# Another order of one period in a graph kernel: low parts of v on VectorE, edge weights on ScalarE, squares turned behind the second products, unlike blocks of TensorE put together

## The chip, the cores and the metric

One core of one Trainium2 chip. The metric is the device time of one execution in microseconds (us); the kernel before took 564.96 us (median of 3 runs, 564.11 to 565.2). The engines are TensorE (PE; its weight loads, PEld, are listed apart), VectorE (DVE), ScalarE (ACT), GpSimd (POOL) and SyncE (SP), which issues all DMAs here.

## The reference, cut to what matters

128 graphs of 128 nodes with 256 features; adj is dense with zeros, b1 and b2 are biases, gamma and beta those of the inner normalisation. Both convolutions share H, Dn and Be.

```python
H  = (adj != 0)                       # [n, node, edge]
w  = adj[:, 0, :]                     # edge weights: the first row
Dn = 1 / einsum('nce,ne->nc', H, w)   # 0 where the sum isn't positive
Be = 1 / H.sum(axis=1)
conv(x, W, b) = Dn * (H @ (Be * (H.T @ (x @ W.T)))) + b
h = relu(conv(x, W1, b1))             # 512 hidden features
h = (h - mean(h)) * rsqrt(var(h) + 1e-5) * gamma + beta
y = conv(h, W2, b2) + x
out = layernorm(x + y)                # no scale, eps 1e-5
```

## The kernel before, in words

**Work of a group.** Four graphs make a group (G4 = 4), so there are 32; `grp(k, off)` numbers them, two to each turn k of a hardware loop. `over_groups` (L228) writes groups 0 and 1 out, loops over 2 to 27 and writes 28 to 31 out, on each engine. All engines run one program each, and semaphores alone join them. Products in fp32r are split in high and low parts (`_hi`, `_lo`): the high part is a copy rounded to fp32r on ACT, the low part the difference, and a product is the sum of three.

For a group g the steps are: `incidence` (L631, DVE) makes H in bf16; `turn_incidence` (L898, PE) transposes it, ACT copies it twice (L501, L507); `sums` (L909, PE) makes node and edge sums in 24 columns of PSUM; `inverses` (L639, DVE) are four small instructions, a reduction of PSUM (`sums8`), `safe` (a maximum), `inv` (reciprocal) and `d_inv` (L650, reads two SBUF tensors); SP writes d_inv to DRAM and reads it back on all partitions (L266); `weigh_edges` (L363, POOL) scales H^T by inv; `square_incidence` (L930, PE) makes S = H Be H^T; `scale_at` (L653, DVE) multiplies it by Dn into `at_sb`; `make_u` (L944, PE, two blocks db in fp32) applies it to x, `u_high` and `u_low` split the result. In the next period `hidden` (L955, PE, four blocks of six products over 512 columns, alternating between two PSUM banks) makes the hidden layer, `h_block` (L481, ACT) applies bias and relu, `h_high` (L489, ACT) and `h_low` (L673, DVE) split it in two halves, and `square` (L496, ACT), `add_pair` (L372, POOL) and `add_squares` (L379, POOL) sum its squares over blocks into `sq_all`. `second` (L995, PE, four graphs b of twelve products) multiplies by W2 into `ps_v`, one bank for each graph, whose column 256 is the sum of h. `turn_squares` (L980, PE) transposes sq_all and `sum_squares` (L680, DVE) reduces it to `q_sum`.

In the period after that: `h_variance` (L686, DVE) makes h_mean, mean_sq, h_raw, h_var; `h_scale` (L388, POOL) the power -1/2; `v_rows` (L703, DVE, halves q of two graphs each) v; `v_high` (L519, ACT) and `low_v` (L355, POOL) split it; `mix` (L1017, PE) applies at to v, its third term of the three reads v_lo; `z_rows` (L714, DVE) adds `xb_sb` (`residual`, L335, POOL: x + b2/2), `z_moments` and `z_variances` (DVE), `z_scale` (L394, POOL) and `z_shifts` (L737, DVE) make the last normalisation, and `normalise` (L531, ACT, four instructions) applies it; SP stores.

**Order within a period** (written by hand; g is the group in `hidden`, g-1 the one in `mix`):
- PE (L1145): sums g+2, hidden 0, 1, edge squares g+1, hidden 2, 3, mix 0, 1, u block 0 of g+1, a first part of second 0, u block 1, more of second 0, mix 2, 3, turn of incidence g+3, rest of second 0, second 1, 2, turn of squares, second 3. Only sums, edge squares, the u blocks and the two turns are not fp32r.
- DVE (L852): h_variance, inverses g+2, incidence g+3, v_rows 0, 1, scale_at g+1, h_low 0, z_rows 0, z_moments 0, h_low 1, z_rows 1, z_moments 1, z_variances, u_low 0, 1, sum_squares, z_shifts.
- ACT (L599): h_block 0, 1, v_high 0, h_high 0, v_high 1, h_block 2, 3, h_high 1, both squares, copies of the turned incidence, u_high, at_high, normalise of g-1.
- POOL (L449): h_scale, edge_columns (L342, a small copy), weigh_edges g+2, residual 0, low_v 0, 1, residual 1, add_pair 0, 1, add_squares, z_scale, low_at g+1 (L348, `at_lo`).
- SP (L296): adj of g+4, store of g-2, d_inv of g+2, x of g+2.

`ps_adj` holds, one after another, the turned incidence, the sums, the edge squares and the turned squares; `adj_bank` (L238) and `turned_bank` (L242) choose other banks for the first groups.

Of the kernel before, what the change touches and what calls it, by code (L numbers as in the profile page):

```python
# [4 lines left out]
F32 = mybir.dt.float32  # L5
# [6 lines left out]
P = 128  # L12
# [4 lines left out]
def hypergraph_block(nc, x, adj, w1, b1, gamma, beta, w2, b2, out):  # L17
# [11 lines left out]
    with ctx:  # L29
# [85 lines left out]

        ps_hid = [ctx.enter_context(nc.psum_tensor(f"hid{i}", [P, 512], F32)) for i in range(2)]
# [83 lines left out]
        v_lo_half_ready = sem("v_lo_half_ready")  # L200
# [41 lines left out]
        def turned_bank(k, off):  # L242

            return ps_y if isinstance(k, int) and grp(k, off) == 0 else ps_adj
# [76 lines left out]
        def _(pool):  # L321
# [33 lines left out]
            def low_v(k, off, q):  # L355
                g, n = grp(k, off), 2 * grp(k, off) + q
                rows = slice(2 * q, 2 * q + 2)
                wait(pool, v_hi_ready, n + 1)
                wait(pool, y_done, G4 * (g - 1) + 2 * q + 2)
                nc.gpsimd.tensor_tensor(v_lo[:, rows], v_sb[:, rows], v_hi[:, rows].bitcast(F32), ALU.subtract  # L360
                                        ).then_inc(v_lo_ready, 1)

# [86 lines left out]
            def iteration(k, off, first, last):  # L449
# [12 lines left out]
                low_v(k, off - 1, 0)  # L462
                low_v(k, off - 1, 1)
# [5 lines left out]
                if not last:  # L469
                    low_at(k, off + 1)  # L470
# [9 lines left out]
        def _(act):  # L480
# [20 lines left out]
            def copy_inc_t_bf(k, off):  # L501
# [3 lines left out]
                nc.scalar.activation(inc_t_bf[:, :, :], adj_bank(k, off)[:, 0:256].bitcast(BF16), ACT.Copy)  # L505

            def copy_inc_t(k, off):  # L507
                g = grp(k, off)
                wait(act, s_done, g - 1)
                nc.scalar.activation(inc_t[:, off % 2], adj_bank(k, off)[:, 0:256].bitcast(BF16), ACT.Copy  # L510
# [14 lines left out]
            def u_high(k, off, db):  # L525
# [3 lines left out]
                nc.scalar.activation(u_hi[:, db], u_bank(k, off, db), ACT.Copy).then_inc(u_hi_ready, 1)  # L529

# [55 lines left out]
            def last_iteration(k, off):  # L586
                h_block(k, off, 0)
# [11 lines left out]
            def iteration(k, off, first, last):  # L599
# [3 lines left out]
                if last:  # L603
                    last_iteration(k, off)
                    return
                h_block(k, off, 0)
# [8 lines left out]
                square(k, off, 1)  # L615
                if exists(k, off + 3):
# [584 lines left out]
```

## Time and profile before

| | |
|---|---|
| profiled execution: its own time, its span | 565.05 us, 562.9 us |
| mean granted clock of TensorE | 0.993 |
| busy: PE, DVE, ACT, POOL | 546.0, 460.6, 390.2, 493.3 us |
| L677 h_lo, DVE, 128x1024, 64 times | mean 1725 ns |
| L360 v_lo, POOL, 128x512, 61 times | mean 1770 ns |
| L368 edge_inc, POOL, 31 times | mean 1044 ns |
| L665 at_sb, L636 inc_bf, L719 z_sb, DVE | mean 1086, 460, 688 ns |
| L642 sums8, L645 safe, L648 inv, L650 d_inv, DVE | mean 183, 197, 203, 189 ns |
| L740 z_shift, DVE, 128x4, 31 times | mean 1204 ns |

A row of a timeline gives the start in us from the span's start, the duration, and how many instructions were merged ("x4"). Products of PE overlap: what one costs is the distance from its start to the next one's. On the other engines too an instruction starts some 0.05 to 0.1 us before the one ahead of it ends.

### The profile page before, as it was taken

The numbers are of one execution on the slowest core, as the hardware profiler recorded it, in microseconds if no ns is written. First come the engines' busy times: TensorE is split into PE (matmuls) and PEld (weight loads), VectorE is DVE, ScalarE is ACT, GpSimd is POOL, SyncE is SP. The second block draws the span as 40 slices with busy tenths as digits, with TensorE's granted clock in tenths as the row PEclk, the third lists the DMA queues.
The fourth block names the chain that finished last, engine by engine and source line by source line (L and its number), as shares of the span: only waits on it lengthen the run. The fifth ranks groups of instructions, "written<-read, shape, count | busy, mean of one in ns | idle before, by whom it ended". The sixth has DMA issues, their size and how long they took to land. (4 is left out here: it accounts for less than half of the span.)

```text
span 562.9 us, 13325 instructions
## 1 busy us (share of the span) xinstructions
PE 546.0 (97%) x4016; PEld 498.7 (89%) x4016; DVE 460.6 (82%) x987; ACT 390.2 (69%) x612; POOL 493.3 (88%) x434
## 2 busy tenths in 40 slices
PE   8899999999999999999999999999999999999983
PEld 7789999899999999999999999999999999999962
DVE  3978888888888888888888888888888888887865
ACT  4756678677668776667877766877676777676661
POOL 3689999999999999999999999999999999998862
PEclk9999999999999999999999999999999999999997
DMA  8133244233234322333323323423323332232112
GB/s 250 45 77 109 81 114 112 57 101 103 75 112 112 84 84 93 95 91 112 105 63 102 104 75 112 112 69 83 109 88 99 112 92 76 76 94 58 39 37 75
DMA packets 60744, 51.85 MB, mean 92 GB/s; under 512 B 6452, under 2 KB 56376, under 8 KB 60728
## 3 DMA queue, kind: packets, MB, share of 16 engines
q1 hardware_dynamic: 60728, 51.65, 31.8%
q8 instruction: 8, 0.13, 0.1%
q14 instruction: 8, 0.07, 0.0%
HBM read 34.80 MB, written 16.84 MB: 92 GB/s over the span
## 5 line engine op out<-in xcount | busy, mean ns | idle before, releaser
L1012 PE MATMUL ps_v<-w_hi,h_hi 128*128 128x258 f32 x512 | 141.2, 298 | 0.3 <-ACT h_hi L494 0.3
L536 ACT ACTIVATE out_sb<-z_sb,z_shift,z_rstd 128x256 f32<-128x256 f32 x124 | 64.5, 590 | 103.6 <-DVE z_shift L740 103.6
L1012 PE MATMUL ps_v<-w_lo,h_hi 128*128 128x256 f32 x512 | 133.2, 282 | 0.0
L376 POOL TENSOR_TENSOR sq_pair<-h_sq 128x512 f32<-128x512 f32 x64 | 109.6, 1731 | 9.3 <-ACT h_sq L499 8.9
L677 DVE TENSOR_TENSOR h_lo<-h_sb,h_hi 128x1024 fp32r<-128x1024 f32 x64 | 110.4, 1725 | 4.2 <-ACT h_hi L494 1.8
L360 POOL TENSOR_TENSOR v_lo<-v_sb,v_hi 128x512 fp32r<-128x512 f32 x61 | 106.8, 1770 | 1.3 <-ACT v_hi L523 1.3
L976 PE MATMUL hid<-u_hi,w_hi 128*128 128x512 f32 x256 | 107.0, 418 | 0.4 <-ACT h_sb L486 0.4
L1012 PE MATMUL ps_v<-w_hi,h_lo 128*128 128x258 f32 x512 | 105.9, 288 | 0.5 <-DVE h_lo L677 0.5
L976 PE MATMUL hid<-u_hi,w_lo 128*128 128x512 f32 x256 | 100.9, 394 | 0.0
L1012 PEld LDWEIGHTS ps_v<-w_hi,h_hi 128*128 128x128 f32 x512 | 97.5, 190 | 0.8 <-ACT h_hi L494 0.5
L1012 PEld LDWEIGHTS ps_v<-w_lo,h_hi 128*128 128x128 f32 x512 | 96.9, 189 | 0.0
L486 ACT ACTIVATE h_sb<-hid,b_col 128x512 f32<-128x512 f32 x128 | 85.0, 679 | 16.1 <-PE hid L976 16.0
L339 POOL TENSOR_TENSOR xb_sb<-x_sb,b_half 128x512 f32<-128x512 f32 x64 | 82.8, 1295 | 0.0
L976 PE MATMUL hid<-u_lo,w_hi 128*128 128x512 f32 x256 | 80.6, 396 | 0.0
L1012 PEld LDWEIGHTS ps_v<-w_hi,h_lo 128*128 128x128 f32 x512 | 78.7, 189 | 0.7 <-DVE h_lo L677 0.7
L494 ACT ACTIVATE h_hi<-h_sb 128x1024 fp32r<-128x1024 f32 x64 | 67.4, 1053 | 1.0
L391 POOL TENSOR_TENSOR h_rstd<-h_var,minus_half 128x4 f32<-128x4 f32 (+1 forms) x33 | 37.9, 1150 | 34.3 <-DVE h_var L700 34.3
L719 DVE SCALAR_TENSOR_TENSOR z_sb<-xb_sb,ps_y 128x512 f32<-128x512 f32 x64 | 44.0, 688 | 27.8 <-PE ps_y L1032 26.2
L950 PE MATMUL hid<-at_sb,x_sb 128*128 128x128 f32 x496 | 65.4, 275 | 0.3 <-DVE at_sb L665 0.3
L499 ACT ACTIVATE h_sq<-h_sb 128x1024 f32<-128x1024 f32 x64 | 63.9, 1043 | 0.0
L950 PEld LDWEIGHTS hid<-at_sb,x_sb 128*128 128x128 f32 x496 | 60.8, 192 | 0.5 <-DVE at_sb L665 0.5
L711 DVE SCALAR_TENSOR_TENSOR v_sb<-ps_v,h_rstd,t_all 128x256 f32<-128x256 f32 x128 | 53.2, 477 | 7.3 <-POOL h_rstd L391 6.2
(132 smaller groups left out, 1078.3 us busy)
## 6 DMA issues: line engine op xcount, KB each, us to landing
x_sb<-in_x SPq DMA_DIRECT2D x32, 512.0 KB, 3.6
out<-out_sb SPq DMA_DIRECT2D x31, 512.0 KB, 3.4
adj_sb<-in_adj SPq DMA_DIRECT2D x32, 256.0 KB, 3.7
d_inv_all<-d_inv_rows SPq DMA_DIRECT2D x30, 256.0 KB, 3.6
w_rows<-in_L_gnn_W SPq DMA_DIRECT2D x2, 512.0 KB, 5.2
out<-out_sb SPq DMA_DIRECT2D x2, 256.0 KB, 2.1
d_inv_rows<-d_inv SPq DMA_DIRECT2D x30, 2.0 KB, 3.4
gamma_all<-in_L_gnn_gamma SPq DMA_DIRECT2D x1, 256.0 KB, 8.0
```

What stands on the lines that cost most here:

```text
L339: nc.gpsimd.tensor_tensor(xb_sb[:, p, 2 * q:2 * q + 2], x_sb[:, p, 2 * q:2 * q + 2], b2_half[:, :, :], ALU.add).then_inc(xb_ready, 1)
L360: nc.gpsimd.tensor_tensor(v_lo[:, rows], v_sb[:, rows], v_hi[:, rows].bitcast(F32), ALU.subtract).then_inc(v_lo_ready, 1)
L376: nc.gpsimd.tensor_tensor(sq_pair[:, i], h_sq[:, 2 * i], h_sq[:, 2 * i + 1], ALU.add).then_inc(pair_ready, 1)
L486: nc.scalar.activation(h_sb[:, hb], ps_hid[hb % 2][:, :], ACT.Relu, bias=b1_col[:, hb:hb + 1]).then_inc(h_ready, 1)
L494: nc.scalar.activation(h_hi[:, two], h_sb[:, two], ACT.Copy).then_inc(h_hi_ready, 1)
L499: nc.scalar.activation(h_sq[:, two], h_sb[:, two], ACT.Square).then_inc(sq_ready, 1)
L536: nc.scalar.activation(out_sb[:, p, b], z_sb[:, b], ACT.Identity, scale=z_rstd[:, b:b + 1], bias=z_shift[:, b:b + 1]).then_inc(out_ready, 1)
L677: nc.vector.tensor_tensor(h_lo[:, two], h_sb[:, two], h_hi[:, two].bitcast(F32), ALU.subtract).then_inc(h_lo_ready, 1)
L711: nc.vector.scalar_tensor_tensor(v_sb[:, b], ps_v[:, b, 0:d_in], h_rstd[:, b:b + 1], t_all[:, :], ALU.mult, ALU.add).then_inc(v_ready, 1)
L950: last = nc.tensor.matmul(u_bank(k, off, db)[:, j * P:(j + 1) * P], x_sb[:, p, j, db * P:(db + 1) * P], at_sb[:, p, j], start=True, stop=True)
L976: last = nc.tensor.matmul(acc[:, :], w[:, db, cols], u[:, db], start=(i == 0), stop=(i == len(terms) - 1))
L1012: last = nc.tensor.matmul(ps_v[:, b, 0:n], h[:, hb, nodes_b], w[:, hb, 0:n], start=(piece == 0 and i == 0), stop=(piece == 2 and i == 1))
```

## The change

It moves work between engines and reorders all four programs:
- `low_v` goes from POOL to DVE, in two halves, and `low_v_half` (L828) goes away; `weigh_edges` goes from POOL to ACT in the periods, as four instructions of 128x128 with `inv` as a scale by partition.
- PE: turn of squares, sums and edge squares stand together around the period's border; u block 0, turn of incidence, u block 1 stand together; hidden 0 to 3 follow each other, and of second 0 only the first part stands ahead of mix 2, 3.
- Banks: the sums go to `ps_y`, the turned squares to the last 128 columns of the four banks of `ps_v`.
- DVE: `sum_squares` and what was `h_variance`, now two functions, begin a period; incidence and scale_at come ahead of v_rows 0, the inverses between v_rows 0 and 1.
- ACT: `normalise` of g-2 begins a period instead of ending the one before; `v_high` 1 comes behind h_block 2.
- POOL: h_scale, edge_columns, residual 0, 1, add_pair 0, 1, add_squares, z_scale, low_at.

```diff
@@ banks
-        def adj_bank(k, off):
+        def turned_inc(k, off):
             return ps_y if isinstance(k, int) and grp(k, off) == 1 else ps_adj
+        def sums_bank(k, off):
+            return ps_adj if isinstance(k, int) and grp(k, off) == 0 else ps_y
+        def turned_squares(k, off):
+            if isinstance(k, int) and grp(k, off) == GROUPS - 1:
+                return ps_adj[:, :].rearrange("p (j i) -> p j i", i=P)
+            return ps_v[:, :, 512 - P:512]
@@ POOL, iteration
-                if exists(k, off + 2):
-                    weigh_edges(k, off + 2)
                 residual(k, off, 0)
-                low_v(k, off - 1, 0)
-                low_v(k, off - 1, 1)
                 residual(k, off, 1)
@@ ACT
+            def weigh_edges(k, off):
...
+                for j in range(G4):
+                    last = nc.scalar.activation(edge_inc[:, p, j], inc_t[:, p, j], ACT.Copy, scale=inv[:, j:j + 1])
+                last.then_inc(edge_inc_ready, 1)
@@ ACT, iteration
+                if not (isinstance(k, int) and grp(k, off) < 2):
+                    normalise(k, off - 2)
                 h_block(k, off, 0)
                 h_block(k, off, 1)
                 v_high(k, off - 1, 0)
                 h_high(k, off, 0)
+                h_block(k, off, 2)
                 v_high(k, off - 1, 1)
-                h_block(k, off, 2)
                 h_block(k, off, 3)
                 h_high(k, off, 1)
                 square(k, off, 0)
                 square(k, off, 1)
+                u_high(k, off + 1, 0)
                 if exists(k, off + 3):
                     copy_inc_t_bf(k, off + 3)
-                for db in range(DB):
-                    u_high(k, off + 1, db)
-                if exists(k, off + 3):
                     copy_inc_t(k, off + 3)
-                if not last:
-                    at_high(k, off + 1)
-                normalise(k, off - 1)
+                u_high(k, off + 1, 1)
+                if exists(k, off + 2):
+                    weigh_edges(k, off + 2)
+                at_high(k, off + 1)
@@ DVE, iteration
-                h_variance(k, off - 1, (0, 1))
+                sum_squares(k, off - 1)
+                h_means(k, off - 1, (0, 1))
+                h_variances(k, off - 1, (0, 1))
+                if exists(k, off + 3):
+                    incidence(k, off + 3)
+                scale_at(k, off + 1)
+                v_rows(k, off - 1, 0)
                 if exists(k, off + 2):
                     inverses(k, off + 2)
-                if exists(k, off + 3):
-                    incidence(k, off + 3)
-                v_rows(k, off - 1, 0)
                 v_rows(k, off - 1, 1)
-                if not last:
-                    scale_at(k, off + 1)
+                low_v(k, off - 1, 0)
                 h_low(k, off, 0)
                 z_rows(k, off - 1, 0)
+                low_v(k, off - 1, 1)
+                h_low(k, off, 1)
                 z_moments(k, off - 1, 0)
-                h_low(k, off, 1)
                 z_rows(k, off - 1, 1)
+                u_low(k, off + 1, 0)
                 z_moments(k, off - 1, 1)
                 z_variances(k, off - 1, 0)
                 z_variances(k, off - 1, 1)
-                if not last:
-                    u_low(k, off + 1, 0)
-                    u_low(k, off + 1, 1)
-                sum_squares(k, off)
+                u_low(k, off + 1, 1)
                 z_shifts(k, off - 1)
@@ PE, mix
+                    if b == 0 and exists(k, off + 3):
+                        wait(pe, sums_read, g + 4)
@@ PE, iteration
                 if exists(k, off + 2):
                     sums(k, off + 2)
-                hidden(k, off, 0)
-                hidden(k, off, 1)
-                if not last:
-                    square_incidence(k, off + 1)
-                hidden(k, off, 2)
-                hidden(k, off, 3)
+                square_incidence(k, off + 1)
+                for hb in range(HB):
+                    hidden(k, off, hb)
                 mix(k, off - 1, 0)
                 mix(k, off - 1, 1)
-                if not last:
-                    make_u(k, off + 1, 0)
+                make_u(k, off + 1, 0)
+                if exists(k, off + 3):
+                    turn_incidence(k, off + 3)
+                make_u(k, off + 1, 1)
                 second(k, off, 0, (0,))
-                if not last:
-                    make_u(k, off + 1, 1)
-                second(k, off, 0, (1,))
                 mix(k, off - 1, 2)
                 mix(k, off - 1, 3)
-                if exists(k, off + 3):
-                    turn_incidence(k, off + 3)
-                second(k, off, 0, (2,))
+                second(k, off, 0, (1, 2))
                 second(k, off, 1)
                 second(k, off, 2)
+                second(k, off, 3)
                 turn_squares(k, off)
-                second(k, off, 3)
```

The waits follow the new banks and places (`sums` waits for z_ready, `square_incidence` for inc_t_ready; in the first periods the turns of incidence 2 and 3 wait for at_ready of 2). The last iteration takes `low_v` on DVE in both halves, behind v_rows.

## Rows read from the trace of the kernel before

**Rows 1.** Section 1 of the page: busy us (share of the span) xinstructions.
```profile
PE 546.0 (97%) x4016; PEld 498.7 (89%) x4016; DVE 460.6 (82%) x987; ACT 390.2 (69%) x612; POOL 493.3 (88%) x434
```

**Rows 2.** Timeline of PE: start us, us, engine, line, operation, out<-in, form, count.
```profile
34.12 0.24 PE L924 MATMUL ps_adj<-count_w,inc_bf 128*128 128x3 bf16 x4
...
265.87 0.65 PE L992 MATMUL ps_adj<-ident,sq_all 128*128 128x128 f32 x4
...
267.81 0.26 PE L924 MATMUL ps_adj<-count_w,inc_bf 128*128 128x3 bf16 x4
...
268.02 0.48 PE L976 MATMUL hid<-u_hi,w_hi 128*128 128x512 f32 x1
268.34 0.40 PE L976 MATMUL hid<-u_hi,w_lo 128*128 128x512 f32 x1
...
270.91 1.05 PE L940 MATMUL ps_adj<-edge_inc,inc_t 128*128 128x128 f32 x8
271.72 0.48 PE L976 MATMUL hid<-u_hi,w_hi 128*128 128x512 f32 x1
...
274.60 0.28 PE L1032 MATMUL ps_y<-v_hi,at_hi 128*128 128x256 f32 x1
...
533.51 0.40 PE L976 MATMUL hid<-u_hi,w_hi 128*128 128x512 f32 x1
```

**Rows 3.** The waits of the weight loads: total us, times, longest.
```profile
PEld ps_adj L992 <- POOL sq_all L385: 4.7, 17, 0.8
```

**Rows 4.** Timeline of DVE in one period.
```profile
260.28 1.75 DVE L677 TENSOR_TENSOR h_lo<-h_sb,h_hi 128x1024 fp32r<-128x1024 f32 x1
...
266.56 0.69 DVE L683 TENSOR_REDUCE q_sum<-ps_adj 128x4 f32<-128x512 f32 x1 [0.94 <-PE ps_adj L992]
267.17 1.25 DVE L740 SCALAR_TENSOR_TENSOR z_shift<-z_mv,z_rstd 128x4 f32<-128x4 f32 x1
268.34 0.15 DVE L690 TENSOR_SCALAR h_mean<-ps_v 128x4 f32<-128x4 f32 x1
...
269.12 0.17 DVE L700 TENSOR_SCALAR h_var<-h_raw 128x4 f32<-128x4 f32 x1
...
270.62 0.49 DVE L711 SCALAR_TENSOR_TENSOR v_sb<-ps_v,h_rstd,t_all 128x256 f32<-128x256 f32 x1
```

**Rows 5.** Timeline of POOL in the same period.
```profile
260.91 3.52 POOL L376 TENSOR_TENSOR sq_pair<-h_sq 128x512 f32<-128x512 f32 x2
264.51 1.30 POOL L385 TENSOR_TENSOR sq_all<-sq_pair 128x512 f32<-128x512 f32 x1
...
267.11 1.29 POOL L352 TENSOR_TENSOR at_lo<-at_sb,at_hi 128x512 fp32r<-128x512 f32 x1
269.43 1.16 POOL L391 TENSOR_TENSOR h_rstd<-h_var,minus_half 128x4 f32<-128x4 f32 x1 [1.03 <-DVE h_var L700]
...
270.56 1.04 POOL L368 TENSOR_TENSOR edge_inc<-inc_t,inv 128x512 f32<-128x512 f32 x1
271.56 1.30 POOL L339 TENSOR_TENSOR xb_sb<-x_sb,b_half 128x512 f32<-128x512 f32 x1
```

**Rows 6.** Timeline of DVE in the first and the last group.
```profile
30.07 1.01 DVE L650 SCALAR_TENSOR_TENSOR d_inv<-sums,inv 128x4 f32<-128x4 f32 x1
...
539.40 0.69 DVE L832 TENSOR_TENSOR v_lo<-v_sb,v_hi 128x512 fp32r<-128x512 f32 x1 [1.56 <-ACT v_hi L523]
540.01 1.22 DVE L677 TENSOR_TENSOR h_lo<-h_sb,h_hi 128x1024 fp32r<-128x1024 f32 x1
```

**Rows 7.** Timeline of POOL in the first group.
```profile
29.77 1.28 POOL L385 TENSOR_TENSOR sq_all<-sq_pair 128x512 f32<-128x512 f32 x1
```

**Rows 8.** Groups by line on ACT: busy us, mean ns, idle before.
```profile
L536 ACT ACTIVATE out_sb<-z_sb,z_shift,z_rstd 128x256 f32<-128x256 f32 x124 | 64.5, 590 | 103.6 <-DVE z_shift L740 103.6
...
L549 ACT ACTIVATE edge_w<-ps_v 128x128 f32<-128x128 f32 x1 | 0.3, 286 | 0.0
```

**Rows 9.** Timeline of ACT: both squares of one group.
```profile
276.48 1.99 ACT L499 ACTIVATE h_sq<-h_sb 128x1024 f32<-128x1024 f32 x2
```

More of the change, by code:

```diff
@@ L353, in low_at @@
                                         ).then_inc(at_lo_ready, 1)
[L355 to L361, printed above, removed]
             def weigh_edges(k, off):
@@ L689, in h_variance @@
                 wait(dve, v_done, G4 * g + 2 * halves[-1] + 2)
+                wait(dve, sq_turned, g + 1)
                 nc.vector.tensor_scalar(h_mean[:, cols], ps_v[:, cols, d_in], 1.0 / d_hid, None, ALU.mult
@@ L705, in v_rows @@
                 wait(dve, h_rstd_ready, 2 * g + q + 1)
-                if isinstance(k, int) and g == GROUPS - 1 and q == 1:
-                    dve.wait_ge(v_lo_half_ready, 1)
-                else:
-                    wait(dve, v_lo_ready, 2 * (g - 1) + q + 1)
+                wait(dve, v_lo_ready, 2 * (g - 1) + q + 1)
                 for b in (2 * q, 2 * q + 1):
@@ L900, in turn_incidence @@
                 wait(pe, inc_ready, g + 1)
-                wait(pe, at_ready, g - 1)
-                if isinstance(k, int) and g == 2:
-                    pe.wait_ge(u_lo_ready, 2)
+                if isinstance(k, int) and g in (2, 3):
+                    pe.wait_ge(at_ready, 2)
+                    wait(pe, inc_t_ready, g)
+                else:
+                    wait(pe, at_ready, g - 1)
                 for j in range(G4):
-                    last = nc.tensor.transpose(adj_bank(k, off)[:, j * 64:(j + 1) * 64].bitcast(BF16), inc_bf[:, j],
+                    last = nc.tensor.transpose(turned_inc(k, off)[:, j * 64:(j + 1) * 64].bitcast(BF16), inc_bf[:, j],
                                                ident_bf[:, :])
@@ L909, in sums @@
             def sums(k, off):
-                g, bank = grp(k, off), adj_bank(k, off)
+                g, bank = grp(k, off), sums_bank(k, off)
                 wait(pe, inc_t_ready, g + 1)
-                if not (isinstance(k, int) and g == 3):
-                    wait(pe, q_summed, g - 2)
+                if isinstance(k, int) and g == 3:
+                    pe.wait_ge(t_ready, 1)
+                elif isinstance(k, int) and g == 2:
+                    pe.wait_ge(sums_read, 2)
+                elif not (isinstance(k, int) and g < 2):
+                    wait(pe, z_ready, 2 * (g - 3))
                 if isinstance(k, int) and g < 4:
@@ L982, in turn_squares @@
                 wait(pe, sq_all_ready, g + 1)
-                if isinstance(k, int) and g == 0:
-                    pe.wait_ge(t_ready, 1)
-                elif exists(k, off + 3):
-                    wait(pe, inc_t_ready, g + 4)
-                elif exists(k, off + 1):
-                    wait(pe, at_ready, g + 2)
-                else:
-                    wait(pe, q_summed, g)
+                if not exists(k, off + 1):
+                    wait(pe, at_ready, g + 1)
+                turned = turned_squares(k, off)
                 for j in range(G4):
-                    last = nc.tensor.transpose(turned_bank(k, off)[:, j * P:(j + 1) * P], sq_all[:, j * P:(j + 1) * P], ident[:, :])
+                    last = nc.tensor.transpose(turned[:, j], sq_all[:, j * P:(j + 1) * P], ident[:, :])
                 last.then_inc(sq_turned, 1)
@@ L1007, in second @@
                             wait(pe, h_hi_ready, 2 * g + piece + 1)
-                        if piece != 1:
-                            wait(pe, h_lo_ready, 2 * g + (piece + 2) // 2)
                     for i, (h, w, hb) in enumerate(terms[piece]):
+                        if b == 0 and h is h_lo and hb % 2 == 0:
+                            wait(pe, h_lo_ready, 2 * g + hb // 2 + 1)
                         n = WIDE if w is w2_hi else d_in
@@ L1027, in mix @@
                     if b % 2 == 0 and i == len(terms) - 1:
-                        if isinstance(k, int) and g == GROUPS - 2 and q == 1:
-                            pe.wait_ge(v_lo_half_ready, 1)
-                        else:
-                            wait(pe, v_lo_ready, 2 * g + q + 1)
+                        wait(pe, v_lo_ready, 2 * g + q + 1)
                     last = nc.tensor.matmul(ps_y[:, (b % 2) * d_in:(b % 2 + 1) * d_in], a[:, p, b], v[:, b],
```

74 lines of the change are left out of this document (39 added, 35 removed).

## The prediction

> **What bounds the kernel now.** I read the page's busy times first: TensorE (PE) is busy 97% of the span, VectorE (DVE) 82%, GpSimd (POOL) 88%, ScalarE (ACT) 69% [rows 1]. PE alone could be the bound, so the next view is its timeline. There one period, a group of four graphs, takes (533.51 - 34.12) / 30 = 16.65 us [rows 2], and its products follow each other nearly without a gap. The reader is to see two kinds of loss in it. The first fp32r product behind a block of another kind (bf16 or fp32) holds PE for 0.32 us, from 268.02 to 268.34, where the twelve products of hidden 0 and 1 (2.89 us in all) leave (2.89 - 0.32) / 11 = 0.234 us for each other one [rows 2]. So a return from such a block costs 0.09 us, and there are six a period: sums, edge squares, two u blocks, the turn of incidence, the turn of squares. The second loss is the wait of that last turn for sq_all, 4.7 us over 17 times, some 0.13 us a period spread over all 30 [rows 3].
>
> **What the change does to PE.** The six blocks become two runs: turn of squares, sums, edge squares; then u, turn of incidence, u. Four returns less give -0.35 us; a little for the changes inside a run, for which I take +0.03 (between 0 and 0.09 each, near zero since sums follow the second product without a gap); the sq_all wait goes if POOL is in time (-0.13). PE alone would then need 16.65 - 0.45 = 16.2 to 16.25 us; I take 16.25. That is -12 us over 30 periods, if nothing else is late.
>
> **What it does to the others**, in costs per period. POOL loses two v_lo and the edge weights, some 4.6 us; it is not near its limit any more. DVE gains two v_lo: each 0.69 us, 0.61 to the next instruction [rows 6]. ACT gains four products of 128x128 with a pointer for scale. A bound from below is 0.29 us each, a plain copy of that shape, and from above 0.59, a 256-wide one with two pointers [rows 8]: 1.1 to 2.4 us, likelier 1.2 to 1.5. ACT waits 103.6 us in all on z_shift [rows 8], 3.3 a period, which covers either end; without that cover it would cost its whole length. The Trainium skill (ScalarE: Activation LUTs, What ACT_TABLE_LOAD costs) gives such an instruction 186 + 93 + 0.833 x 128 = 386 ns, 93 of them overlapped, so about 1.25 us for four: an estimate by that page inside the same bounds. The queue of SP gets d_inv some 3 us later, at about 6 us of a period; its two transfers end well before the at_sb of the next period that reads them, so I cost that at nothing.
>
> **What becomes late.** Squares are now turned at the end of a period, so q_sum, which was read a whole second product ahead, starts the chain to v. Let S be the start of the turn of squares and D the start of q_sum. From the trace D is at least S + 0.69 (265.87 to 266.56) [rows 2, 4]. The chain: q_sum 0.61, mean to h_var 0.78, POOL starts h_rstd 0.31 later, at D + 1.70 [rows 4, 5]; v_rows of the first half 1.19 after that, at D + 2.89 [rows 4, 5]. Incidence and at_sb fit ahead of it. Then, on DVE: two v rows 0.79 (four take 1.66 [rows 4]), the four small instructions of the inverses, 0.9 (means of 0.18 to 0.20 in the table, and the steps between them), two v rows 0.79, v_lo 0.69. Undisturbed, v_lo of the first half would be there at D + 6.1. PE wants it at S + 0.41 + 0.02 + 0.21 + 0.82 for the first run, 2 x 2.88 - 0.09 for hidden 0 to 3, 0.24 for the first two terms of mix: S + 7.4 [rows 2]. With D = S + 0.9 there is 0.4 us to spare.
>
> **The step that decides.** It is not undisturbed. An instruction of DVE that reads two SBUF operands stands still while a POOL product is under way: d_inv, whose mean is 0.19 us (the table in the section on the profile), took 1.01 us at 30.07 and ended with POOL's sq_all at 31.05 [rows 6, 7]; z_shift takes 1.25 us for 128x4 and ends with at_lo in the same way [rows 4, 5]; h_lo takes 1.75 instead of 1.22 [rows 4, 6]. Today d_inv runs beside the small pow of POOL and is free. In the new order the inverses stand between the two halves of v rows, and POOL, which no longer has edge weights there, is in the two residual additions just then: the first starts 1.13 us behind the start of h_rstd (269.43 to 270.56), D + 2.83, the second ends two times 1.28 later, at D + 5.4 [rows 5]. d_inv comes to its turn at about D + 4.5, in the second addition, and is held for some 0.9 us; in-order DVE holds the second half of v rows behind it, and behind them v_lo, h_lo and z rows. v_lo reaches PE at D + 5.38 + 0.79 + 0.69 + 0.05 = D + 6.91. PE then needs 16.25 - 7.38 = 8.87 us to the next S, so a period is at least 0.69 + 6.91 + 8.87 = 16.47 us, and more if D is later than S + 0.69.
>
> D is later, by a second loop. From D + 5.38 DVE runs v rows 0.79, v_lo 0.61, h_lo 1.14, z rows 0.61, v_lo 0.61 and starts the second h_lo at D + 9.14, which ends at D + 10.36 (costs without conflict [rows 6], z rows by the same overlap). POOL's first pair of squares is ready before that and waits for it, as at 260.91, where h_lo of 260.28 ended at 262.03. From the end of h_lo to the start of sq_all 264.51 - 262.03 = 2.48, from there to at_lo 2.60, to DVE's next 1.23 (267.11 to 268.34) [rows 4, 5]: the next D comes 16.67 us behind this one. Other periods have up to 0.09 more ahead of the additions (the small copy and the pow vary), so I take 16.72. The Trainium skill (SBUF — State Buffer, Who interferes with whom) says that a tensor_scalar in a two-port mode contends too; by that rule `safe`, at D + 4.0, waits for the end of the first addition and pushes the second by about 0.1 us, and the period would be 16.8. No row here shows it in this place.
>
> **The sum.** 16.72 against 16.65 is +0.07 us in each of 29 periods: +2.0. The one without inverses (g = 30) runs at 16.25: -0.4. The prologue may lose 0.2 (the third turn of incidence now waits for at_sb) and the last iteration gain as much; both occur once. Against the profiled execution's own 565.05 us that is 566.7; the median shown is 564.96, so nothing is to be added. I round to 567. The bounds: the loop is a sum of some dozen steps read to 0.01 us, and the same step differs by 0.02 to 0.09 between periods; 16.60 and 16.86 us a period give 563.2 and 570.7.
>
> **Rivals.**
> (a) d_inv isn't held, or v_lo is in time all the same: PE stays the bound at 16.25 us, 565.05 - 12 = 553 us. For it: all other slacks that I worked out are positive (v_lo 0.4, first h block 0.2, sq_all 1.3 us). Against it: the three held instructions of rows 4 and 6, and that d_inv lies in the middle of the second addition, not at an edge. It decides if the hold is under 0.4 us.
> (b) The loss moves on: if DVE is another 0.5 us late, POOL's first pair (ready some 3.4 us behind the end of hidden 3: 1.88 to the squares, 1.04 for the first, 0.4 for the v_hi moved ahead [rows 2, 9]) starts ahead of the second h_lo, which then waits 1.3 us for it, and the second pair for h_lo. That costs 0.2 us more a period: 16.95 us, 565.05 + 29 x 0.3 = 573 to 575 us. For it: the two are 0.5 us apart. Against it: h_lo comes first as I work it out.
> (c) The change doesn't do on PE what it says: runs of unlike blocks pay at each change inside what they save behind. Then PE needs 16.25 + 0.3 = 16.55 us; without the hold that is 562 us, with it 16.7 to 16.9 and part of the main case. Nothing in the rows speaks for it.
>
> **How the numbers follow.** Main case 0.58, (a) 0.25, (b) 0.10, (c) or a part of the hold, 555 to 563 us, 0.07. A measurement tells about 0.2% from no change, 1.1 us: 563.9 to 566.1 counts as the same. Of the main case I put a tenth below, 0.16 of the whole within, the rest above. Faster: 0.25 + 0.07 + 0.06 = 0.38; same 0.16; slower 0.36 + 0.10 = 0.46. The cases have both signs, so the likeliest one's own range is 563 to 571 us; the range for all has to reach down to (a) and stops short of (b): 552 to 571.5.
>
> **What would show it.** In the profile after: products behind other blocks with 0.32 us to the next only twice a period; d_inv with a mean near 1 us instead of 0.19; PE waiting for v_lo on DVE ahead of the third term of mix by some 0.2 to 0.4 us in nearly every period; h_lo's first half at 1.2 us, and POOL's pairs long instead. A period of 16.25 us and a short d_inv would refute the step that decides; a period above 16.9 would mean another stall that I haven't seen, ahead of hidden 2 (ACT behind the four normalising instructions, now first in its program) being the place to look.

## The result, and the profile after

The changed kernel takes 569.11 us (median of 4 runs, 568.74 to 569.53) where the kernel before takes 564.54 (4 runs beside it, 563.54 to 565.20): ratio 1.0083, 95% interval 1.0064 to 1.0101. It is slower, by 4.6 us; 567.0 was forecast. The profiled execution takes 568.93 us with a span of 567.1, against 565.05 and 562.9 before; its mean granted clock of TensorE is 0.995, so the clock is no part of the difference.

The page's first section, to be held beside [rows 1] (busy us, share of the span, instructions):

```profile
PE 546.8 (96%) x4016; PEld 501.3 (88%) x4016; DVE 482.1 (85%) x1048; ACT 421.1 (74%) x728; POOL 349.2 (62%) x344
```

GpSimd (POOL) went from 88% to 62%, and ScalarE (ACT), which took over the edge weights, is busy 31 us more, as intended; both have room. TensorE (PE) is as busy as before in a longer span, so it waits for something new. The view of the waits (total us, times, longest us) names it, where [rows 3] named sq_all:

```profile
ACT out_sb L536 <- DVE z_shift L743: 84.3, 31, 5.9
...
PEld ps_y L1039 <- DVE v_lo L835: 9.3, 29, 0.6
```

In each of 29 periods PE's weight load stands 0.32 us for v_lo of VectorE (DVE). The reader should not take the larger number of ACT for a cause: ACT has time to spare, PE has none. The group view (busy us, mean ns | idle before) says what DVE does instead:

```profile
L652 DVE SCALAR_TENSOR_TENSOR d_inv<-sums,inv 128x4 f32<-128x4 f32 x32 | 28.1, 877 | 1.1
...
L647 DVE TENSOR_SCALAR safe<-sums 128x8 f32<-128x8 f32 x32 | 12.2, 381 | 1.1
```

d_inv, four numbers a partition, takes 877 ns on average instead of 189, and safe 381 instead of 197. One period of DVE shows where (start, length):

```profile
271.36 0.69 DVE L685 TENSOR_REDUCE q_sum<-ps_v 128x4 f32<-128x512 f32 x1
...
275.35 0.40 DVE L647 TENSOR_SCALAR safe<-sums 128x8 f32<-128x8 f32 x1
...
276.02 0.98 DVE L652 SCALAR_TENSOR_TENSOR d_inv<-sums,inv 128x4 f32<-128x4 f32 x1
276.93 0.86 DVE L714 SCALAR_TENSOR_TENSOR v_sb<-ps_v,h_rstd,t_all 128x256 f32<-128x256 f32 x2
277.71 0.67 DVE L835 TENSOR_TENSOR v_lo<-v_sb,v_hi 128x512 fp32r<-128x512 f32 x1
278.31 1.21 DVE L679 TENSOR_TENSOR h_lo<-h_sb,h_hi 128x1024 fp32r<-128x1024 f32 x1
```

and POOL beside it:

```profile
273.06 1.25 POOL L388 TENSOR_TENSOR h_rstd<-h_var,minus_half 128x4 f32<-128x4 f32 x1 [1.66 <-DVE h_var L706]
...
274.42 2.56 POOL L344 TENSOR_TENSOR xb_sb<-x_sb,b_half 128x512 f32<-128x512 f32 x2
```

The second residual addition (xb_sb) ends at 274.42 + 2.56 = 276.98, and d_inv, begun at 276.02, ends at 277.00. safe ends with the first addition in the same way (275.70 and 275.75). Behind d_inv stand the second half of v and v_lo, which ends at 278.38. PE in the same stretch:

```profile
270.73 0.60 PE L1002 MATMUL ps_v<-ident,sq_all 128*128 128x128 f32 x4
271.16 0.24 PE L939 MATMUL ps_y<-count_w,inc_bf 128*128 128x3 bf16 x4
...
271.37 1.14 PE L955 MATMUL ps_adj<-edge_inc,inc_t 128*128 128x128 f32 x8
272.26 0.48 PE L991 MATMUL hid<-u_hi,w_hi 128*128 128x512 f32 x1
...
278.05 0.28 PE L1039 MATMUL ps_y<-v_hi,at_lo 128*128 128x256 f32 x1
278.44 0.39 PE L1039 MATMUL ps_y<-v_lo,at_hi 128*128 128x256 f32 x1
278.66 0.28 PE L1039 MATMUL ps_y<-v_hi,at_hi 128*128 128x256 f32 x1
...
279.01 1.05 PE L965 MATMUL hid<-at_sb,x_sb 128*128 128x128 f32 x8
279.90 0.39 PE L916 MATMUL ps_adj<-ident_bf,inc_bf 128*128 128x128 bf16 x4
280.13 1.11 PE L965 MATMUL hid<-at_sb,x_sb 128*128 128x128 f32 x8
280.99 0.36 PE L1022 MATMUL ps_v<-w_hi,h_hi 128*128 128x258 f32 x1
281.19 0.28 PE L1022 MATMUL ps_v<-w_lo,h_hi 128*128 128x256 f32 x1
```

Two things are to be seen. The third term starts 0.39 us behind the second term instead of 0.12, and the one behind it 0.22 later instead of 0.12: the stall costs 0.27 and the restart another 0.10, together 0.37 us a period. And putting the odd blocks (those that aren't fp32r) beside each other wins little: the edge squares now hold PE for 0.89 us (271.37 to 272.26) where they held it 0.81 [rows 2]. The period is 16.82 us (q_sum starts at 254.54 and at 271.36), against 16.65.

### The profile page after: what moved, and what is told of

It is laid out like the page before. It is cut to its first block and busy times, and to the rows that moved or that the text cites. A ratio compares the mean times of both kernels' runs of the same rounds, so it can differ in the third digit from the quotient of the medians.

```text
span 567.1 us, 13396 instructions
## 1 busy us (share of the span) xinstructions
PE 546.8 (96%) x4016; PEld 501.3 (88%) x4016; DVE 482.1 (85%) x1048; ACT 421.1 (74%) x728; POOL 349.2 (62%) x344
## 5 line engine op out<-in xcount | busy, mean ns | idle before, releaser
L373 POOL TENSOR_TENSOR sq_pair<-h_sq 128x512 f32<-128x512 f32 x64 | 94.1, 1489 | 139.4 <-ACT h_sq L490 139.4
L1022 PE MATMUL ps_v<-w_hi,h_hi 128*128 128x258 f32 x512 | 136.8, 289 | 0.0
L536 ACT ACTIVATE out_sb<-z_sb,z_shift,z_rstd 128x256 f32<-128x256 f32 x124 | 64.4, 590 | 84.3 <-DVE z_shift L743 84.3
L477 ACT ACTIVATE h_sb<-hid,b_col 128x512 f32<-128x512 f32 x128 | 87.7, 686 | 37.1 <-PE hid L991 37.0
L1022 PE MATMUL ps_v<-w_hi,h_lo 128*128 128x258 f32 x512 | 103.6, 284 | 0.5 <-DVE h_lo L679 0.5
L991 PE MATMUL hid<-u_hi,w_hi 128*128 128x512 f32 x256 | 103.7, 405 | 0.3 <-ACT h_sb L477 0.3
L679 DVE TENSOR_TENSOR h_lo<-h_sb,h_hi 128x1024 fp32r<-128x1024 f32 x64 | 77.6, 1213 | 1.1 <-ACT h_hi L485 1.0
L743 DVE SCALAR_TENSOR_TENSOR z_shift<-z_mv,z_rstd 128x4 f32<-128x4 f32 x31 | 37.3, 1204 | 42.7 <-POOL z_rstd L398 42.7
L388 POOL TENSOR_TENSOR h_rstd<-h_var,minus_half 128x4 f32<-128x4 f32 (+1 forms) x33 | 39.1, 1185 | 53.5 <-DVE h_var L706 53.5
L991 PEld LDWEIGHTS hid<-u_lo,w_hi 128*128 128x128 f32 x256 | 48.1, 188 | 11.8 <-DVE u_lo L672 0.2
L991 PEld LDWEIGHTS hid<-u_hi,w_hi 128*128 128x128 f32 x256 | 48.3, 189 | 10.5 <-ACT h_sb L477 0.8
```

The source lines that it names most:

```text
L373: nc.gpsimd.tensor_tensor(sq_pair[:, i], h_sq[:, 2 * i], h_sq[:, 2 * i + 1], ALU.add).then_inc(pair_ready, 1)
L388: nc.gpsimd.tensor_tensor(h_rstd[:, cols], h_var[:, cols], minus_half[:, cols], ALU.pow).then_inc(h_rstd_ready, len(halves))
L477: nc.scalar.activation(h_sb[:, hb], ps_hid[hb % 2][:, :], ACT.Relu, bias=b1_col[:, hb:hb + 1]).then_inc(h_ready, 1)
L536: nc.scalar.activation(out_sb[:, p, b], z_sb[:, b], ACT.Identity, scale=z_rstd[:, b:b + 1], bias=z_shift[:, b:b + 1]).then_inc(out_ready, 1)
L679: nc.vector.tensor_tensor(h_lo[:, two], h_sb[:, two], h_hi[:, two].bitcast(F32), ALU.subtract).then_inc(h_lo_ready, 1)
L743: nc.vector.scalar_tensor_tensor(z_shift[:, :], z_mv[:, :, 0], -1.0, z_rstd[:, :], ALU.mult, ALU.mult).then_inc(z_shift_ready, 1)
```

## The experiments

Each was timed beside the kernel before on the same chip: experiments 1 to 4 on one, 5 to 8 on a second, 9 to 11 on a third. The kernel before took 565.04, 565.04 and 564.09 us there, medians of 13, 19 and 13 runs. Ratios are to it, with 95% intervals, and comparisons across the three can be off by the 0.2% between them.

**1. d_inv alone is moved.** The kernel after, with d_inv behind the first v_lo on DVE, where it waits for nothing and delays little:

```
                 if exists(k, off + 2):
-                    inverses(k, off + 2)
+                    inverses(k, off + 2, later=True)
                 v_rows(k, off - 1, 1)
                 low_v(k, off - 1, 0)
+                if exists(k, off + 2):
+                    keep_d_inv(k, off + 2)
                 h_low(k, off, 0)
```

> Theory (d_inv stands still behind POOL's second residual addition, and that alone makes v_lo late): d_inv now comes behind v_lo of the first half, when POOL is idle, so it takes about 0.2 us, PE's wait for v_lo on DVE (9.3 us in 29 times) is gone, and a period falls from 16.82 to what PE alone needs, 16.45 us: 557 to 560 us. Rival (DVE's own load, v_lo included, is the bound in any order): DVE does the same work, so 566 us or more.

Measured: 559.41 us, ratio 0.9905 (0.9888 to 0.9923). One instruction of 0.15 us, put three places later, is worth 9.7 us (9.5 against experiment 3, which ran on the same chip and leaves the hold in): the changed kernel becomes faster than the one before. DVE in one period of it:

```profile
271.22 0.88 DVE L840 TENSOR_TENSOR v_lo<-v_sb,v_hi 128x512 fp32r<-128x512 f32 x1
272.02 0.15 DVE L657 SCALAR_TENSOR_TENSOR d_inv<-sums,inv 128x4 f32<-128x4 f32 x1
```

and PE:

```profile
265.29 0.60 PE L1009 MATMUL ps_v<-ident,sq_all 128*128 128x128 f32 x4
...
272.61 0.28 PE L1046 MATMUL ps_y<-v_hi,at_lo 128*128 128x256 f32 x1
272.73 0.28 PE L1046 MATMUL ps_y<-v_lo,at_hi 128*128 128x256 f32 x1
...
281.75 0.60 PE L1009 MATMUL ps_v<-ident,sq_all 128*128 128x128 f32 x4
```

safe and inv stand as before (269.91, 0.41 us, and 270.35). v rows read PSUM and are not held (270.47, 0.83 us for two); v_lo is, by 0.2 us, and is in time. The stall is gone and the period is 16.46 us, 0.36 less: that is the stall and the restart read above (0.37), and 29 x 0.36 = 10.4 us against the 9.6 between the two spans (567.1 and 557.5). PE waits for nothing in these periods now, so 16.46 is what it needs by itself in this order, where 16.25 was forecast.

**2. The inverses ahead of incidence**, beside the small pow of POOL, as in the kernel before:

```
                 h_variances(k, off - 1, (0, 1))
+                if exists(k, off + 2):
+                    inverses(k, off + 2)
                 if exists(k, off + 3):
                     incidence(k, off + 3)
...
-                if exists(k, off + 2):
-                    inverses(k, off + 2)
                 v_rows(k, off - 1, 1)
```

> Theory: the inverses ahead of incidence meet only POOL's small pow, d_inv takes 0.2 us; v rows of the first half start 0.9 us later than in the changed kernel, those of the second some 0.9 us earlier than they did behind the hold, v_lo of the first half at D + 6.1 instead of D + 6.35 + 0.7: 557 to 561 us. Rival (DVE's load): 566 us or more. A second rival: the later v rows make v_hi on ACT late for v_lo, 562 to 565 us.

Measured: 563.28 us, ratio 0.9970 (0.9959 to 0.9980). The time is the second rival's, but its path isn't. d_inv is free (mean 163 ns), but all of the inverses now stand ahead of both halves of v, and ACT waits for v:

```profile
ACT v_hi L514 <- DVE v_sb L714: 12.6, 28, 0.7
```

v_lo is still in time: it ends at 274.94, and the third term starts at 275.31, 0.12 behind the second. What comes late is the third block of the hidden layer, which stands behind `v_high` 0 and `h_high` 0 in ACT's program and whose PSUM bank the first u block takes (`make_u` waits for h_ready):

```profile
275.07 0.67 ACT L477 ACTIVATE h_sb<-hid,b_col 128x512 f32<-128x512 f32 x1
```

```profile
275.79 1.16 PE L965 MATMUL hid<-at_sb,x_sb 128*128 128x128 f32 x8
276.79 0.39 PE L916 MATMUL ps_adj<-ident_bf,inc_bf 128*128 128x128 bf16 x4
```

The u block starts 0.05 us behind the end of h_sb (275.74) and takes 1.00 us instead of 0.89; over the periods the stall ahead of it averages 0.05 and the u block 0.99, 16.63 us a period instead of 16.46. So the place matters as well as the hold: 3.9 us of the 9.7 are lost again.

**3. at_lo waits for z_shift.** POOL's at_lo holds z_shift at 1.23 us [rows 4, 5], ahead of q_sum; with the wait it starts behind it:

```
                 z_scale(k, off - 1, (0, 1))
+                wait(pool, z_shift_ready, grp(k, off))
                 low_at(k, off + 1)
```

> at_lo on POOL waits for z_shift, so z_shift takes 0.16 us instead of 1.23 and the loop through DVE and POOL is about 1 us shorter; d_inv stays held. Theory (the loop through PE is as long: 0.69 + 7.08 + 9.11 = 16.88 us): 566 to 570 us, q_sum again right behind the turn of squares, PE's wait for v_lo stays near 0.3 us a period. Rival (the loop through the pairs of squares and z_shift is the bound): a period under 16.6 us, 555 to 563 us.

Measured: 568.94 us, ratio 1.0071 (1.0053 to 1.0088), as the kernel after. z_shift falls to a mean of 162 ns, and DVE waits that time for the turned squares instead, while PE's wait stays:

```profile
DVE q_sum L686 <- PE ps_v L1003: 32.0, 31, 1.4
PEld ps_y L1040 <- DVE v_lo L836: 9.4, 29, 0.6
```

This separates the two loops of the prediction. The one through POOL's squares, at_lo and z_shift gets 1.03 us of slack (32.0 / 31) and nothing changes, so PE's loop alone sets this period: turned squares, q_sum, v, v_lo, third term, turned squares. It doesn't show that the other was shorter. Of its length z_shift gave up 1.07 us (1.23 less 0.16), and 1.03 came out as slack: with z_shift held, the other loop is as long to within 0.04 us.

**4. Edge weights back on POOL**, behind the residual additions (weigh_edges leaves ACT's program, and stands behind residual(k, off, 1) in POOL's).

> The edge weights go back to POOL, behind the second residual addition, everything else as in the changed kernel. Theory (POOL products in that stretch hold DVE): the product of 1.04 us starts at D + 5.6 and holds v_lo of the first half by 0.3 us more, so 29 x 0.3 = 9 us on top: 575 to 580 us. Rival (only the additions ahead of v rows matter, and ACT is relieved by 1.3 us a period): 566 to 570 us.

Measured: 573.18 us, ratio 1.0143 (1.0124 to 1.0161): slower than after, by 4.1 us, half of what was expected. edge_inc stands from 278.34 to 279.38, over the start of the first v_lo (279.11), which takes 0.82 us instead of 0.67. The period is 16.96 us, 0.14 more, and 29 x 0.14 = 4.1. That part of the change, the edge weights on ACT, is right: ACT's four products take 37.3 us in 29 periods (mean 412 ns), 1.29 us a period, covered by its wait for z_shift, 84.3 us in all.

**5. PE's odd blocks put beside their like.** On top of experiment 1, edge squares go ahead of the sums, and both u blocks ahead of the turn of incidence, so that fp32 stands beside fp32:

```
+                square_incidence(k, off + 1)
                 if exists(k, off + 2):
                     sums(k, off + 2)
-                square_incidence(k, off + 1)
...
+                make_u(k, off + 1, 1)
                 if exists(k, off + 3):
                     turn_incidence(k, off + 3)
-                make_u(k, off + 1, 1)
```

> On top of the kernel with d_inv moved (559.4 us, a period of 16.46 us): edge squares ahead of the sums, and both u blocks ahead of the turn of incidence, so fp32 and bf16 blocks meet twice less in a period. In the changed kernel the edge squares take 0.89 us and u block 0 0.89 us to the next start, against 0.81 before. Theory (a change of kind inside a run costs some 0.07 us): 0.10 to 0.16 us less a period, 554.5 to 556.5 us. Rival (the cost sits in the blocks' places, or another engine binds at once): 558.5 to 560 us.

Measured: 558.90 us, ratio 0.9880 (0.9853 to 0.9906). The rival holds, and the theory, that blocks of one kind cost nothing beside each other, fails:

```profile
266.14 1.06 PE L962 MATMUL ps_adj<-edge_inc,inc_t 128*128 128x128 f32 x8
267.04 0.24 PE L946 MATMUL ps_y<-count_w,inc_bf 128*128 128x3 bf16 x4
...
273.64 1.95 PE L972 MATMUL hid<-at_sb,x_sb 128*128 128x128 f32 x16
275.43 0.39 PE L923 MATMUL ps_adj<-ident_bf,inc_bf 128*128 128x128 bf16 x4
```

The edge squares take 0.90 us behind the fp32 turn of squares too, and two u blocks in a row take 1.79 us, not 2 x 0.81. The period is 16.49 us, no shorter than the 16.46 of experiment 1.

**6. Experiments 5 and 3 together.**

> As the one before, and at_lo on POOL waits for z_shift, so that q_sum no longer stands behind a z_shift of 1.23 us. Theory (with the shorter program of TensorE the loop through z_shift would be the longer one, by less than 0.1 us a period): equal to the kernel before it or up to 2 us faster, 553.5 to 556 us. Rival (z_shift is not on the path): equal within 0.3 us.

Measured: 558.69 us, ratio 0.9878 (0.9851 to 0.9904), the same as experiment 5 and the lowest time of the study. z_shift is not on the path here either.

**7. POOL's second residual addition waits for d_inv**, so that d_inv isn't held where it stands:

```
                 residual(k, off, 0)
+                if exists(k, off + 2):
+                    wait(pool, d_inv_ready, grp(k, off) + 3)
                 residual(k, off, 1)
```

> The changed kernel, with one wait added: POOL's second residual addition waits for d_inv. Theory (whatever reads two SBUF operands on VectorE stands still behind a POOL product): d_inv takes 0.2 us, but the second addition now runs from D + 5.0 to D + 6.3 and holds v_lo of the first half instead, which then takes some 1.2 us: 566 to 569 us. Rival (only the hold of d_inv costs): d_inv free and v_lo in time, 559 to 561 us.

Measured: 563.14 us, ratio 0.9969 (0.9952 to 0.9986), between the two expectations. DVE:

```profile
273.41 0.16 DVE L654 SCALAR_TENSOR_TENSOR d_inv<-sums,inv 128x4 f32<-128x4 f32 x1
...
274.28 1.23 DVE L837 TENSOR_TENSOR v_lo<-v_sb,v_hi 128x512 fp32r<-128x512 f32 x1
```

and POOL:

```profile
273.65 1.31 POOL L344 TENSOR_TENSOR xb_sb<-x_sb,b_half 128x512 f32<-128x512 f32 x1 [0.54 <-DVE d_inv L654]
```

The later addition now ends at 274.96 and holds v_lo, 1.23 us instead of 0.67, as the theory said; but v rows were let through meanwhile, and v_lo still ends at q_sum + 6.76 (275.51 - 268.75) instead of + 7.02. PE asks for it at about that time: the third term starts 0.12 and 0.20 us behind the second by turns, a stall of 0 to 0.08, but the product behind it comes 0.20 to 0.23 later instead of 0.12 each time. The stall of 0.04 on average and the restart of 0.10 make the period 16.59 us, and 29 x 0.13 = 3.8 is what this run loses against experiment 1 (563.14 and 559.41). The hold follows the addition to whichever instruction is there; what it costs is what stands behind that one.

**8. v_lo back on POOL**, behind both residual additions, the rest as after.

> The changed kernel with v_lo back on POOL, behind the residual additions, in all periods but the last. Theory (d_inv held as before; v_lo of the first half ends at D + 6.9 on POOL as on VectorE, and h_lo is held instead): 567 to 571 us, d_inv still near 0.9 us. Rival (VectorE's load is the bound, 1.2 us a period less of it): 558 to 563 us.

Measured: 566.99 us, ratio 1.0032 (1.0018 to 1.0046), at the lower edge of what was expected and 2.1 us faster than after. d_inv is held as before (mean 906 ns), and POOL's v_lo holds h_lo in turn (mean 1420 ns instead of 1213). But v_lo doesn't stand behind d_inv any more: PE's stall ahead of the third term is 0.13 us instead of 0.27, and the period 16.71.

**9. The kernel before with v_lo on DVE**, that part alone: low_v leaves POOL's program, the first half stands behind scale_at and the second behind z_rows(k, off - 1, 0) in DVE's.

> The kernel before with one part of the change alone: v_lo on VectorE, the rest as it was. If TensorE bounds the kernel before and the part only takes 2 x 0.7 us more of VectorE, the time is TensorE's own: 561 to 564 us, with the wait for sq_all gone or as it was. Rival (VectorE's load, or what GpSimd's additions hold of it, makes something late): 565 us or more.

Measured: 569.16 us, ratio 1.0087 (1.0064 to 1.0110). I expected TensorE's own time; the rival holds. The move alone costs as much as the whole change. PE's wait for sq_all is 7.0 us over 24 times, where [rows 3] has 4.7 over 17. DVE:

```profile
275.69 1.46 DVE L831 TENSOR_TENSOR v_lo<-v_sb,v_hi 128x512 fp32r<-128x512 f32 x1
...
280.06 1.20 DVE L675 TENSOR_TENSOR h_lo<-h_sb,h_hi 128x1024 fp32r<-128x1024 f32 x1
```

v_lo stands in the second residual addition (the two run from 274.04 to 276.60) and takes 1.46 us. DVE has no gap from there to the end of the second h_lo at 281.26, for which POOL's squares wait, and the turn of squares for them (285.10, 3.84 us behind). From one turn to the next is 285.10 - 268.35 = 16.75 us, so here the loop through DVE and POOL sets the period. The kernel before has the same 3.84 us at its end (h_lo of 260.28 ends at 262.03, the turn starts at 265.87 [rows 2, 4]), but the head of its loop is PE's: z rows ahead of that h_lo wait for mix, in

```profile
258.89 0.69 DVE L719 SCALAR_TENSOR_TENSOR z_sb<-xb_sb,ps_y 128x512 f32<-128x512 f32 x1 [0.33 <-PE ps_y L1032]
```

The loop that makes its period 16.65 so goes from the turn through PE to the first two graphs of mix, then through DVE and POOL back to the turn.

This run also shows what PE needs by itself in the order of before, for its program is the same and some turns find sq_all ready:

```profile
66.94 0.60 PE L1000 MATMUL ps_adj<-ident,sq_all 128*128 128x128 f32 x4
67.30 0.36 PE L1020 MATMUL ps_v<-w_hi,h_hi 128*128 128x258 f32 x1
...
83.42 0.65 PE L1000 MATMUL ps_adj<-ident,sq_all 128*128 128x128 f32 x4
```

From 66.94 to 83.42 PE has no stall: 16.48 us (another such stretch, from 302.50, takes 16.47). And the turn takes 0.36 there, not the 0.41 of the turns that waited, in the kernel before nearly all of them: such a wait costs 0.05 more behind it.

**10. The run of PE broken up.** On top of experiment 1, the second u block and the turn of incidence go back to the places that they have in the kernel before:

```
-                if exists(k, off + 3):
-                    turn_incidence(k, off + 3)
-                make_u(k, off + 1, 1)
                 second(k, off, 0, (0,))
+                make_u(k, off + 1, 1)
...
+                if exists(k, off + 3):
+                    turn_incidence(k, off + 3)
```

> The kernel after with d_inv behind v_lo 0 (as in e1_d_inv_later, 559.4 us), and with the second block of u and the turn of the incidence back at the places of the kernel before, so that TensorE's run of like blocks is broken in two more places. The prediction's step (each return to the fp32r products costs 0.09 us, whatever stands between) makes the period 0.18 us longer: 564 to 565.5 us. The theory formed since (an fp32 block costs its 0.09 us whoever follows, only the bf16 turn's return is saved by putting it beside another odd block): at most 0.09 us per period, 559.4 to 562 us.

Measured: 559.37 us, ratio 0.9910 (0.9888 to 0.9931), to be held beside the 559.41 of experiment 1. Half of the regrouping is undone and nothing is lost that the times show; the period reads 16.47 us, 0.01 more. The prediction's price of a return is refuted:

```profile
274.99 1.05 PE L972 MATMUL hid<-at_sb,x_sb 128*128 128x128 f32 x8
275.80 0.36 PE L1029 MATMUL ps_v<-w_hi,h_hi 128*128 128x258 f32 x1
276.00 0.28 PE L1029 MATMUL ps_v<-w_lo,h_hi 128*128 128x256 f32 x1
...
277.08 0.40 PE L923 MATMUL ps_adj<-ident_bf,inc_bf 128*128 128x128 bf16 x4
277.28 0.49 PE L1029 MATMUL ps_v<-w_hi,h_lo 128*128 128x258 f32 x2
277.61 0.28 PE L1029 MATMUL ps_v<-w_hi,h_hi 128*128 128x258 f32 x1
```

Here a u block takes 0.81 and the product behind it 0.20 instead of 0.12; in the run of experiment 1 it takes 0.89 and the next block nothing extra. The turn of incidence, too, has its 0.08 to 0.09 behind it here (0.33 us for the two products instead of 0.24), and in experiment 1 in the u block behind it (274.33 to 275.19, 0.86). So each odd block costs its 0.08 or 0.09 once, whatever comes behind it; the 0.09 that even the newer theory allowed for the bf16 block isn't saved either.

**11. Both moves undone on DVE.** Experiment 1 with v_lo back on POOL behind the residual additions (as in 8).

> The kernel after with d_inv behind v_lo 0, and with v_lo back on GpSimd behind its residual additions. Theory (the order on the path from the square mean to the third term decides, and v_lo behind both residual additions is late there): v_lo of the first half ends about 6.93 us behind the start of q_sum, where TensorE asks for it at 6.8, and each stall brings a restart of 0.1: 0.2 to 0.3 us per period, 563 to 568 us. Rival (with d_inv out of the way v_lo's engine is indifferent): 558.5 to 560.5 us.

Measured: 565.43 us, ratio 1.0015 (1.0003 to 1.0027). The theory holds. v_lo of the first half runs on POOL from 274.50, for 1.31 us. PE:

```profile
268.29 0.60 PE L1017 MATMUL ps_v<-ident,sq_all 128*128 128x128 f32 x4
...
275.62 0.28 PE L1054 MATMUL ps_y<-v_hi,at_lo 128*128 128x256 f32 x1
275.87 0.39 PE L1054 MATMUL ps_y<-v_lo,at_hi 128*128 128x256 f32 x1
276.09 0.28 PE L1054 MATMUL ps_y<-v_hi,at_hi 128*128 128x256 f32 x1
```

v_lo ends at 275.81 and PE would have taken it at 275.74: a stall of 0.13 and a restart of 0.10, or 0.23 us in each of 29 periods, 6.7 us, the difference of the two spans (564.2 and 557.5).

## Why the prediction was right, and where it was not

**The step that decides held.** The forecast had d_inv held for about 0.9 us by the second residual addition, v_lo late for the third term by 0.2 to 0.4 us in nearly every period, the first h_lo at 1.2 us, and as the sum 567.0. The trace shows 0.98, a wait of 0.32 in 29 periods, and 1.21; the time is 569.1, slower as forecast. Experiment 1 takes away nothing but d_inv's place and gets 9.7 us. Rival (a), that d_inv isn't held or doesn't matter, is refuted by the trace after, and rival (b) as well: h_lo came first (263.82, the first pair 264.46), and the period is 16.82 us and not 16.95.

**The term that was mis-sized is PE by itself**: 16.25 us was forecast (the sum as written gives 16.20), experiment 1 shows 16.46. The step was "a return from such a block costs 0.09 us", four returns less, -0.35. The 0.09 was read rightly, and the error was to give it to the return. It comes behind an odd block whatever follows, a block of its own kind too (experiments 5 and 10); as forecast, 0.32 us stands behind such a block only at the border of a run, but inside the run the blocks themselves are that much longer. Counted from the timelines, the run of squares, sums and edge squares takes 0.43 + 0.21 + 0.89 and 0.08 behind it, 1.61 us. Without a wait the same three took 0.36 + 0.09 (experiment 9), 0.21 + 0.08, 0.81 + 0.08, 1.63. The second run, u, turn and u, takes 0.89 + 0.23 + 0.86 + 0.08 = 2.06 where it took 2.07. So grouping saves 0.02 or 0.03 us a period, not 0.32, and PE's own 16.48 in the old order against 16.46 in the new says the same.

The wait for sq_all was worth more than the prediction gave it. Its 0.13 doesn't follow from [rows 3], where 4.7 / 30 is 0.16; but the last second product ahead of the turn takes 0.43 and 0.31 by turns in the kernel before instead of 0.24, and that is 0.13. With it goes the 0.05 that the turn loses behind a wait. 16.65 - 0.13 - 0.05 - 0.02 = 16.45, where 16.46 is measured. Rival (c), to which I gave no evidence and 0.07, is what PE does, though it named 16.55; with the hold, which is there, it counted as part of the main case.

**Two loops were equal, and one of them was read far too short.** I had PE's loop at 16.47 us and the one through the second h_lo, POOL's squares and z_shift at 16.72, and took the latter. Both read 16.82 in the trace. Experiment 3 frees the second and nothing moves, so PE's alone gives this period, and the second one is as long to within 0.04 us. The parts of PE's:

| part of PE's loop | forecast | measured |
|---|---|---|
| start of the turn of squares to start of q_sum | 0.69 | 0.63 |
| q_sum to start of h_rstd | 1.70 | 1.70 |
| q_sum to the first residual addition | 2.83 | 3.06 |
| q_sum to the second half of v | 5.38 | 5.57 |
| q_sum to third term on PE | 6.91 | 7.08 |
| third term to the next turn | 8.87 | 9.11 |
| period | 16.47 | 16.82 |

The residual additions come 0.23 later because h_rstd ran 1.21 us to the next instruction instead of 0.96, and d_inv's end comes with them. Of the 0.24 in the part before the period, 0.10 is the restart of PE behind its stall, for which I had no term, and the rest is the odd blocks. That the total and its direction came out is so in part by luck. The loop that I took was 0.10 short and PE's own 0.35. With PE's loop alone, as I read it, the sum would have been 565.05 - 29 x 0.18 - 0.4 = 559.4 us, faster; it is the other loop, which turned out equal, that kept the forecast on the right side. 0.10 us in 29 periods is 2.9 us; the forecast lacks 2.1, the rest lies around the periods.

**The rule on `safe`.** The mean of safe rose from 197 to 381 ns, and in the period shown it ends with POOL's first addition. The Trainium skill (SBUF — State Buffer, Who interferes with whom) has a tensor_scalar in a two-port mode contend with GpSimd, and the trace agrees in that safe is held. But the two additions take 2.56 us, not pushed by it, and d_inv ends with the second one however late it starts: this hold costs nothing here. That the period by that rule, 16.8, is near the measured 16.82 is no proof of it.

**v_lo's place.** The prediction costed two v_lo on DVE as 0.61 us each to the next instruction. The experiments show that the part has no price of its own (all but the first of the comparisons that follow are between different chips or times, and can be off by 1 us). In the order of before it costs 5.1 us (experiment 9 against 564.09): v_lo falls into the residual addition, and DVE carries the loop. In the order of after with d_inv held it costs 2.1 us (569.11 against the 566.99 of experiment 8). With d_inv out of the way it gives 6.0 (565.43 of experiment 11 against 559.41). Together the last four times say that the hold of d_inv costs 9.7 us only because v_lo stands behind it on DVE: with v_lo on POOL, moving d_inv is worth 1.6 (566.99 against 565.43), for PE's stall stays at 0.13.

**What stays open.** Why h_rstd takes 0.96 us to the next instruction in one place and 1.21 in another was not tried. Nor was whether the kernel of experiment 6 can lose the remaining 0.08 us behind each odd block, for which those products would perhaps have to be of the same type as the others.

## What to carry to other kernels

A tiny VectorE instruction with two operands in SBUF can cost a whole microsecond when GpSimd works on a large tile beside it, and with it everything behind it in order. When work is moved, lay the other engine's long instructions over the new order, and put the held kind where it is free or where nobody waits behind it. Before one prices a boundary between blocks by the gap behind it, look whether the gap belongs to the block: a place where two such blocks already stand together would have told. A wait that a change removes can be worth more than its length, as PE also restarts behind it. And where two loops are near each other, a trace shows both at the same length; freeing one tells whether the other is enough to hold the period, and the slack that comes out, how long the freed one was.

## What the runs showed of the hardware

- DVE's hold by POOL isn't a matter of size: d_inv (128x4) 877 ns or 152, z_shift (128x4) 1204 or 162, by whether a 128x512 addition or subtraction of POOL is under way; in the rows shown the held one ends within 0.05 us of POOL's instruction. v rows, whose one operand is in PSUM, ran unheld beside the same additions (0.86 us for two).
- POOL's small pow doesn't hold DVE: d_inv beside it took 0.16 us (experiment 2's mean is 163 ns).
- An fp32 block of eight 128x128 products holds PE 0.81 us, and 0.08 more comes behind it, before an fp32r product, a bf16 block or another fp32 block; two in a row take 1.79 us. The turn of squares loses its own too: 0.43 us to the next block when the bf16 sums follow, 0.36 and then 0.09 when an fp32r product does.
- A stall of PE costs about 0.10 more behind it, even a stall that can hardly be read: ahead of the third term of mix the next product starts 0.20 to 0.23 us later instead of 0.12, after stalls of 0.27 (after), 0.13 (experiment 11) and 0 to 0.08 (experiment 7). Ahead of a u block it is 0.10 (0.99 instead of 0.89 us, experiment 2), ahead of the turn of squares 0.05 (0.41 instead of 0.36, experiment 9).
